# The last stage's first product in two steps of rank 32, a head's copy on VectorE, and a last row stored by tiles

**Profiler page.** One profiled execution on the slowest core, in us unless ns is written; L12 is line 12 of the kernel. 1 busy time (PEld: TensorE's weight loads), 2 busy tenths in 40 slices (PEclk: granted clock), 3 DMA queues, 4 the chain that ended last, 5 costly groups with the idle time before them and its releaser, 6 DMA issues.

```text
span 123.8 us, 2508 instructions; the slowest of 8 cores (121.7 to 123.8 us)
## 1 busy us (share of the span) xinstructions
PE 113.9 (92%) x761; PEld 83.6 (68%) x762; DVE 86.9 (70%) x348; ACT 70.3 (57%) x219; POOL 63.8 (52%) x68
## 2 busy tenths in 40 slices
PE   5998989998999699899999999999999998989891
PEld 1454666764685396676786787687678666678890
DVE  6544878656699969896778669869768796744411
ACT  3224180564135726956955865775695594995350
POOL 4234170352446983788497866498489572000400
DMA  3598999200000000000000000000000000000011
GB/s 77 95 236 151 279 351 330 105 5 0 0 0 0 3 0 5 0 0 5 0 0 5 0 0 0 5 0 3 3 0 0 5 0 0 0 0 8 0 42 42
DMA packets 3741, 5.44 MB, mean 44 GB/s; under 512 B 1134, under 2 KB 2671, under 8 KB 3728
## 3 DMA queue, kind: packets, MB, share of 16 engines
q1 hardware_dynamic: 3086, 5.02, 13.0%
q10 hardware_dynamic: 578, 0.13, 1.7%
q0 software_dynamic: 64, 0.13, 0.5%
HBM read 5.02 MB, written 0.26 MB: 43 GB/s over the span
## 4 chain that ended last, share of the span: by engine, by line
PE 73%; DVE 10%; ACT 5%; DMA 5%; issue 3%; SPq 1%; POOL 1%; DVEq 0%; ACTq 0%
PE bank L1051 10%; PE bank L1099 9%; PE bank L1067 9%; PE bank L1079 7%; PE bank L1037 6%; PE bank L1125 6%; DMA x<-in_x_dram 5%; PE bank L946 3%; PE bank L922 3%; PE bank L1084 3%; PE bank L1029 2%; PE bank L869 2%; PE bank L907 2%; PE bank L917 2%; ACT turned L776 1%
## 5 line engine op out<-in xcount | busy, mean ns | idle before, releaser
L641 POOL TENSOR_TENSOR rope_b<-rope_s,rope_tab 128x512 f32<-128x512 f32 x16 | 20.4, 1273 | 16.5 <-DVE rope_s L460 14.4
L650 POOL TENSOR_TENSOR qk<-rope_a,rope_b 128x512 f32<-128x512 f32 x15 | 19.1, 1276 | 1.2
L588 POOL TENSOR_TENSOR rstd<-var_eps,minus_half 128x2 f32<-128x2 f32 x8 | 5.9, 742 | 25.6 <-DVE var_eps L320 25.5
L776 ACT ACTIVATE turned<-bank 128x512 f32<-128x512 f32 x32 | 17.4, 595 | 2.2 <-PE bank L1084 2.0
L1051 PE MATMUL bank<-hT,w_attn 128*128 128x256 f32 x64 | 16.5, 381 | 0.0
L1067 PE MATMUL bank<-qk 64*128 64x128 f32 (+1 forms) x128 | 14.8, 350 | 1.2 <-ACT val L802 1.2
L785 ACT ACTIVATE probs<-bank,nmax 128x256 f32<-128x256 f32 x32 | 15.4, 481 | 0.0
L481 DVE CUSTOM_DVE_ANT_0 bank<-bank,causal 128x256 f32<-128x256 f32 x32 | 14.9, 466 | 0.0
L1099 PE MATMUL bank<-turned,val 128*64 128x256 f32 (+1 forms) x128 | 13.9, 338 | 0.8 <-ACT turned L776 0.8
L783 ACT ACTIVATE probs<-bank,nmax 128x128 f32<-128x128 f32 x32 | 11.8, 368 | 3.1 <-DVE nmax L481 3.1
L1099 PEld LDWEIGHTS bank<-turned,val 128*64 128x64 f32 x128 | 8.0, 136 | 8.1 <-issue 5.9
(11 more groups left out here) (119 smaller groups left out, 223.5 us busy)
## 6 DMA issues: line engine op xcount, KB each, us to landing
w_attn<-in_w_attn_dram SPq DMA_DIRECT2D x3, 512.0 KB, 6.8
wmod<-in_wmod_dram SPq DMA_DIRECT2D x4, 192.0 KB, 7.1
w<-in_w_dram SPq DMA_DIRECT2D x2, 256.0 KB, 7.7
rope_tab<-in_rope_dram SPq DMA_DIRECT2D x1, 512.0 KB, 8.0
woT<-in_woT_dram SPq DMA_DIRECT2D x1, 512.0 KB, 9.2
x<-in_x_dram SPq DMA_DIRECT2D x2, 128.0 KB, 4.3
out_dram<-x SPq DMA_DIRECT2D x2, 128.0 KB, 1.7
m_bias<-in_m_bias_dram SPq DMA_DIRECT2D x1, 130.0 KB
```

The lines of the kernel that those rows point to most:

```text
L641: pool.tensor_tensor(rope_b[:, u % 2, :], rope_s[:, u % 2, :], rope_tab[:, 2:4, :].rearrange("p a t -> p (a t)"), ALU.mult)\
L650: pool.tensor_tensor(qk[:, u % QK_DEPTH, :], rope_a[:, u % 2, :], rope_b[:, u % 2, :], ALU.add)\
L776: act.activation(turned[:, h % 4, :], turn_bank(u, side)[:, :], ACT.Copy).then_inc(turned_out, 1)
```

**Starting point.**

- time, median of 3 runs: 125.72 us (125.34 to 127.27)
- profiled execution: time, span of its slowest core: 125.64 us, 123.8 us
- TensorE matmul busy: 113.9 us (92%)
- VectorE busy: 86.9 us (70%)
- ScalarE busy: 70.3 us (57%)
- GpSimd busy: 63.8 us (52%)
- chain that ended last: TensorE, VectorE, ScalarE, DMA: 73%, 10%, 5%, 5%

**Computes.**

```python
h = _layernorm(x) * (1 + ca) + sa
x = x + ga * _L1_attn_ref(h, wq, wk, wv, wo)        # 16 heads of 64, causal
h = _layernorm(x) * (1 + cb) + sb
# low-rank feed-forward: D=128, F=512, rank 32
P = einsum('bsd,dr->bsr', h, U1)
H = gelu(einsum('bsr,rf->bsf', P, V1) + b1)
Q = einsum('bsf,fr->bsr', H, U2)
x = x + gb * (einsum('bsr,rd->bsd', Q, V2) + b2)
```

**Patch.**

`up` takes two steps. U1 is repeated four times side by side, so that one product (`reduce_up`) gives U1ᵀh on each quarter of 32 partitions; it is copied to SBUF (`hu`, ScalarE for the first row, VectorE for the second), and four products of 32 rows, each on its own quarter of the array's rows, give the four chunks. One semaphore increment of 4 follows the last of them, and the GELUs wait for it. The product U1 V1 and its copy go. The first row's reduction and the output product of unit 13 stand behind the last `turn`. The last head's turned probabilities are copied by VectorE, not by ScalarE. The first row's `down` is no longer split by the second row's transposes. The second row's `down` writes one bank for each tile; each tile is added on its own and stored by its own DMA, the second one issued by ScalarE.

```diff
-DOWN_Y = (6, 5)
+DOWN_Y = ((6, 6), (5, 7))
+HU_BANKS = (1, 4)
...
-        u1T = sb("u1T", [RANK, D])
-        v1 = sb("v1", [RANK, F])
+        u1 = sb("u1", [P, FC * RANK])
+        v1 = sb("v1", [FC * RANK, P])
+        hu = sb("hu", [FC * RANK, ROWS, T])
...
@@ sync
-            for r in range(ROWS):
-                sp.wait_ge(each["x"][r], nth("x", GELU))
-                sp.dma_start(out[:, r * NT:(r + 1) * NT, :], row_tiles(r)).then_inc(s_out, 16)
-            sp.wait_ge(s_out, 16 * ROWS)
+            sp.wait_ge(each["x"][0], nth("x", GELU))
+            sp.dma_start(out[:, 0:NT, :], row_tiles(0)).then_inc(s_out, 16)
+            sp.wait_ge(each["x"][last_row], nth("x", GELU))
+            sp.dma_start(out[:, TILES - NT:TILES - 1, :], x[:, TILES - NT:TILES - 1, :]).then_inc(s_out, 16)
+            sp.wait_ge(s_out, 16 * (ROWS + 1))
...
@@ vector
+            dve.wait_ge(turned_ps, 2 * UNITS)
+            dve.tensor_copy(turned[:, (2 * UNITS - 1) % 4, :], turn_bank(UNITS - 1, 1)[:, :]).then_inc(last_turned, 1)
             scale_heads(UNITS - 2)
             scale_heads(UNITS - 1)
...
-            for r in range(ROWS):
-                add_gated(GELU, r, bank[DOWN_Y[r]][:, 0:T])
+            add_gated(GELU, 0, bank[DOWN_Y[0][0]][:, 0:T])
+            dve.wait_ge(L[GELU]["hu_ps"][last_row], 1)
+            dve.tensor_copy(hu[:, last_row, :], bank[HU_BANKS[last_row]][:, 0:T]).then_inc(L[GELU]["hu"][last_row], 1)
+            dve.wait_ge(each["biased"][last_row], nth("biased", GELU))
+            for j in range(NT):
+                i = last_row * NT + j
+                dve.wait_ge(each["y"][last_row], nth("y", GELU) + j)
+                dve.tensor_tensor(x[:, i, :], x[:, i, :], bank[DOWN_Y[last_row][j]][:, j * P:(j + 1) * P], ALU.add)\
+                   .then_inc(each["x"][last_row], 1)
...
@@ scalar
-            act.wait_ge(uv_ps, 1)
-            act.activation(uv1[:, :], bank[5][:, :], ACT.Copy).then_inc(uv_copied, 1)
...
                 turned_to_sbuf(u, 0)
-                turned_to_sbuf(u, 1)
+                if u < UNITS - 1:
+                    turned_to_sbuf(u, 1)
...
             def gelus(r):
+                act.wait_ge(L[GELU]["up"][r], FC)
                 for c in range(FC):
-                    act.wait_ge(L[GELU]["up"][r], c + 1)
                     act.activation(hid[:, r, c, :], up_place(c), ACT.Gelu_apprx_tanh, bias=b1[:, c:c + 1]).then_inc(L[GELU]["act"][r], 1)
 
             act.activation(unused[:, :], ident[:, 0:1], ACT.Gelu_apprx_tanh)
+            act.wait_ge(L[GELU]["hu_ps"][0], 1)
+            act.activation(hu[:, 0, :], bank[HU_BANKS[0]][:, 0:T], ACT.Copy).then_inc(L[GELU]["hu"][0], 1)
             act.wait_ge(s_rank_w, 80)
             for r in range(ROWS):
                 gelus(r)
+            act.wait_ge(each["x"][last_row], nth("x", GELU) + 1)
+            act.dma_start(out[:, TILES - 1, :], x[:, TILES - 1, :]).then_inc(s_out, 16)
...
@@ tensor
-            pe.wait_ge(s_rank_w, 80)
-            low_rank(5, 0)
...
+            def reduce_up(r):
+
+                pe.wait_ge(each["h"][r], nth("h", GELU))
+                pe.matmul(bank[HU_BANKS[r]][:, 0:T], u1[:, :], hT[:, r, :], start=True, stop=True)\
+                  .then_inc(L[GELU]["hu_ps"][r], 1)
+
             def up(r):
 
-                pe.wait_ge(each["h"][r], nth("h", GELU))
+                pe.wait_ge(L[GELU]["hu"][r], 1)
+                if r > 0:
+                    pe.wait_ge(L[GELU]["act"][r - 1], FC)
                 for c in range(FC):
-                    pe.matmul(up_place(c), uv1[:, c * P:(c + 1) * P], hT[:, r, :], start=True, stop=True)\
-                      .then_inc(L[GELU]["up"][r], 1)
+                    rows = slice(c * RANK, (c + 1) * RANK)
+                    last = pe.matmul(up_place(c), v1[rows, :], hu[rows, r, :], start=True, stop=True)
+                last.then_inc(L[GELU]["up"][r], FC)
...
-                        last = pe.matmul(bank[DOWN_Y[r]][:, j * P:(j + 1) * P], hid[:, r, c, j * P:(j + 1) * P],
-                                         uv2_gated[:, r, c, :], start=(c == 0 and j == 0), stop=(c == FC - 1),
-                                         skip_group_check=True)
-                if c == FC - 1:
-                    last.then_inc(each["y"][r], 1)
+                        last = pe.matmul(bank[DOWN_Y[r][j]][:, j * P:(j + 1) * P], hid[:, r, c, j * P:(j + 1) * P],
+                                         uv2_gated[:, r, c, :], start=(c == 0 and (j == 0 or r == last_row)),
+                                         stop=(c == FC - 1), skip_group_check=True)
+                        if c == FC - 1 and (j == NT - 1 or r == last_row):
+                            last.then_inc(each["y"][r], 1)
...
@@ turn
-                if u == UNITS - 1:
-                    project_out(u - 2)
                 pe.wait_ge(inv_done, u + 1)
...
@@ weigh
-                pe.wait_ge(turned_out, 2 * u + 2)
+                pe.wait_ge(turned_out, 2 * u + (1 if u == UNITS - 1 else 2))
+                if u == UNITS - 1:
+                    pe.wait_ge(last_turned, 1)
...
             turn(UNITS - 1)
+            project_out(UNITS - 3)
+            reduce_up(0)
             weigh(UNITS - 2)
             weigh(UNITS - 1)
             project_out(UNITS - 2)
             project_out(UNITS - 1)
             up(0)
-            down(0, range(0, 2))
+            down(0)
             to_d_major(GELU, 1, halves(bank[4]))
-            down(0, range(2, FC))
+            reduce_up(1)
             up(1)
             down(1)
```

More of the change, by code:

```diff
@@ L110, in program @@
         b1 = sb("b1", [P, FC])
-        uv1 = sb("uv1", [P, F])
         uv2 = sb("uv2", [P, FC, D])
@@ L212, in program @@
             ATTEND: phase("attend", "v_ps", "v"),
-            GELU: phase("gelu", "up", "act"),
+            GELU: phase("gelu", "hu_ps", "hu", "up", "act"),
         }
@@ L217, in program @@
             sem(f"attend_{n}") for n in ("qk_ps", "swapped", "turned_cos", "turned_sin", "added_by_dve", "added_by_pool"))
+        last_turned = sem("attend_last_head_turned")
         oT_ps, oT_out, y_add = (sem(f"attend_{n}") for n in ("oT_ps", "oT", "y_add"))
@@ L284, in _ @@
             sp.dma_start(full(w2), a["w2"]).then_inc(s_w2, 16)
-            for dst, name in ((u1T, "u1T"), (v1, "v1"), (u2T, "u2T"), (v2, "v2"), (b1, "b1")):
+            for dst, name in ((u1, "u1"), (v1, "v1"), (u2T, "u2T"), (v2, "v2"), (b1, "b1")):
                 sp.dma_start(full(dst), a[name]).then_inc(s_rank_w, 16)
@@ L683, in _ @@
                     pool.wait_ge(gate_done, GELU + 1)
-                    pool.wait_ge(uv_copied, 2)
+                    pool.wait_ge(uv_copied, 1)
                     gate_down(0)
@@ L760, in _ @@
             act.activation(hm[0:RANK_MASK, :], bank[5][0:RANK_MASK, 0:T], ACT.Copy).then_inc(L[CHOOSE]["hm"][1], 1)
-            act.wait_ge(uv_ps, 2)
+            act.wait_ge(uv_ps, 1)
             act.activation(uv2[:, :, :].rearrange("p c d -> p (c d)"), bank[4][:, :], ACT.Copy).then_inc(uv_copied, 1)
@@ L949, in feed_out, with low_rank_out @@
                     last.then_inc(each["y"][r], 1)
[L951 to L957, removed]
+            def low_rank_out(b):
+                for c in range(FC):
+                    last = pe.matmul(bank[b][:, c * D:(c + 1) * D], u2T[:, c * P:(c + 1) * P], v2[:, :],
+                                     start=True, stop=True)
                 last.then_inc(uv_ps, 1)
@@ L1006, in _ @@
             pe.wait_ge(gate_copied, 8)
-            low_rank(4, 1)
-            pe.wait_ge(uv_copied, 1)
+            pe.wait_ge(s_rank_w, 80)
+            low_rank_out(4)
             reduce_h()
@@ L1012, in _ @@
             to_d_major(ATTEND, 0, halves(bank[6]))
-            pe.wait_ge(uv_copied, 2)
+            pe.wait_ge(uv_copied, 1)
             find_logits_1(1)
             find_hidden(1, 0)
+            def reduce_up(r):
+                pe.wait_ge(each["h"][r], nth("h", GELU))
+                pe.matmul(bank[HU_BANKS[r]][:, 0:T], u1[:, :], hT[:, r, :], start=True, stop=True)\
+                  .then_inc(L[GELU]["hu_ps"][r], 1)
             def up(r):
-                pe.wait_ge(each["h"][r], nth("h", GELU))
+                pe.wait_ge(L[GELU]["hu"][r], 1)
+                if r > 0:
+                    pe.wait_ge(L[GELU]["act"][r - 1], FC)
                 for c in range(FC):
-                    pe.matmul(up_place(c), uv1[:, c * P:(c + 1) * P], hT[:, r, :], start=True, stop=True)\
-                      .then_inc(L[GELU]["up"][r], 1)
+                    rows = slice(c * RANK, (c + 1) * RANK)
+                    last = pe.matmul(up_place(c), v1[rows, :], hu[rows, r, :], start=True, stop=True)
+                last.then_inc(L[GELU]["up"][r], FC)
             def down(r, chunks=range(FC)):
@@ L1223 @@
         "woT": i["L1_attn_wo"].T.reshape(PAIRS, P, D).transpose(1, 0, 2),
-        "u1T": i["L1_ffn_U1"].T,
-        "v1": i["L1_ffn_V1"],
+        "u1": np.tile(i["L1_ffn_U1"], (1, FC)),
```

(1 more changed line is left out.)

**Outcome.** New time over old: 1.0137, so slower.

| | before | after |
|---|---|---|
| time, median of 6 runs | 125.53 us (124.76 to 127.27) | 127.66 us (126.12 to 128.33) |
| ratio of undisturbed runs | 1 | 1.0137 (95%: 1.0090 to 1.0184) |
| profiled execution: time, slowest span | 125.64 us, 123.8 us | 128.33 us, 126.5 us |

The change costs 1.4%, some 1.7 us. The granted clock is the share of TensorE's full speed that it was given; a core whose mean over the whole span is under 0.99 is called low.

What follows compares the result with a forecast made beforehand. The prediction took TensorE's chain of waits at the kernel's end as the bound. Its terms +0.2, +0.55, +0.65 and -0.3 us were summed to +1.1; it forecast 126.6 us, range 125.4 to 127.4.

Steps and rivals of the forecast that it cites:

- The removed early product cost nothing.: Early 512-column product and its copy: removal gains nothing, as TensorE waits for VectorE's hidden values anyway, at 24.85 us.
- The reduction ahead of the last weighings costs 0.2 us.: Last attention weighings: a reduction of 0.45 us in front, with about 0.1 us wait for inverted sums, adds 0.2 us.
- The four quarters overlap only as neighbours, 1.1 us.: Up's four rank-32 products: not all at once, five passes of 0.22 us, so 1.1 us instead of 1.81.
- The rule read from the scores on two halves: Scores on two row halves, 0.88 us against 1.28 serial: a product's two passes follow each other, only neighbours overlap.
- If the four quarters run at once, up takes 0.5 us and the time is 125.6 us.: Strongest rival, on up: transposes then do not wait, up 0.5 us, total 125.6 us, no slower; no chance given.
- The second row's transposes wait 0.55 us behind the undivided down.: First row's GELUs start after all four products; its down ends 0.55 us after the normalised second row: +0.55 us.
- From the modulated second row to the end of down 4.5 us instead of 3.85.: Second row: reduction, VectorE copy, handovers, up, GELUs and last pair of down total 4.5 us against 3.85: +0.65 us.
- Tiled adds and half stores give 0.3 us.: Kernel's end: tiled adds shorten the 0.42 us by 0.14, half stores perhaps 0.15: -0.3 us.
- four terms: Weighings' reduction +0.2, transposes' wait +0.55, second row's chain +0.65, tiled adds and stores -0.3 us; sum +1.1 us.

**Why the prediction had the direction right, and where it was wrong.**

The main cause of the loss is the split of the first product into two steps of rank 32. With one step and everything else of the change kept, the kernel took 125.55 us, 0.9984 of the kernel before; with the two steps alone put into the kernel before, 1.0120 of it. The split lengthens the chain on every core. Together with the rest of the change it also leaves TensorE idle so often that on some cores its clock falls to half during the last product.

The chain, from rows of cores that kept their clock, in us:

| stretch | before | after | one step, rest of the change |
|---|---|---|---|
| modulation of the first row to the last attention sum | 5.47 | 5.54 | 5.09 |
| to the modulation of the second row | 3.45 | 3.71 | 3.81 |
| to the first of its last sums | 4.41 | 5.12 | 4.26 |
| last sums | 0.42 | 0.48 | 0.48 |
| total | 13.75 | 14.85 | 13.64 |

The first row's modulation starts at 107.92, 106.63 and 107.24 us in the three kernels, the last attention sum at 113.39, 112.17 and 112.33. After the last sum the span went on for 2.13 us before (123.8 less 121.67) and 2.02 after (123.5 less 121.48), so the whole is +1.10 - 0.11 = +1.0 us after.

The prediction was 126.6 us, +0.9 on its base of 125.72, with a range of 125.4 to 127.4; its own terms add up to +1.1. Measured was a ratio of 1.0137, which is 1.7 us; the median of all six runs, 127.66 us, lies above the range. Point by point:

- "The removed early product cost nothing." Nothing speaks against it: at 22 to 28 us the hidden values of VectorE still end TensorE's wait, and the product behind them starts 0.84 us after they begin, 24.41 against 23.57 (before, 25.69 against 24.85).
- "The reduction ahead of the last weighings costs 0.2 us." It cost 0.07. The reduction took 0.43 us, near the forecast, but the two weighings ran without a gap and took 1.45 us, not twice 0.87. Without the reduction that stretch is 0.38 us shorter than before, with VectorE's copy and the moved output product; the reduction takes it back.
- "The four quarters overlap only as neighbours, 1.1 us." Wrong: 0.69 to 0.76 us in the chain for the four, against 1.81 before. The rule read from the scores on two halves (whose serial time is 1.35 us at the stated rate, not 1.28) did not hold for quarters. The Trainium skill, page "TensorEngine Tiling (Array Packing)", section "Tiling Modes", says that different tiles can load weights and multiply in parallel; the trace agrees, as the four took 0.71 us together and one product alone took 0.70.
- "If the four quarters run at once, up takes 0.5 us and the time is 125.6 us." The condition of this rival was nearly met, with 0.71 us, and its time was not. It took what the up saves off the chain in full; the point on the second row below shows why less came off.
- "The second row's transposes wait 0.55 us behind the undivided down." They cost 0.26 (3.71 against 3.45). The down did end 0.53 us after the normalised row was ready (115.55 and 115.02), but the transposes started 0.16 us before that end, they had waited 0.05 us before too, and they took 0.38 us instead of 0.44.
- "From the modulated second row to the end of down 4.5 us instead of 3.85." It was 4.70 against 3.84, and this is the term that makes the loss. Before the up stand a reduction of 0.70 us (not 0.45: in a stream it took 0.43, alone 0.70) and a copy of 0.42. The up took 0.71 and not 1.1. But behind it the forecast had the wrong path, over four GELUs to the last pair of down, 2.3 us; in the trace the down group starts 0.62 us after the first GELU and then takes 2.02 us itself, 2.64 in all. In the kernel before, too, TensorE ended that stretch: up and down followed each other there without a gap. The 1.1 us saved on TensorE brought 0.48 us on the chain, the earlier start of down behind the first GELU, since the GELUs had started beside the later chunks of the long product already: 0.71 us after its start, and 0.78 after that of the short one.
- "Tiled adds and half stores give 0.3 us." They gave 0.2: the last sum ends 0.36 us after down and not 0.45, the rest 0.11 sooner.
- That the chain came to +1.0 us, near the +1.1 of the sum, is partly luck: two of its four terms were too large, by 0.42 us together, and two too low, by 0.31.
- What failed is the sum itself: it took TensorE's clock as constant. The idle times of 0.75, 0.71, 0.52 and 0.69 us come from waits such as it listed, but it priced them as waits alone. In two profiled executions of the changed kernel 5 of 16 cores went to a granted clock of 0.50 in the last down product, which then took 3.28 to 3.62 us instead of 2.02. Over all executions 26 of 88 cores were low (of the 7 low ones in the profiles 5 fell there and 2 before 20 us), in the kernel before 6 of 232. As the metric is the slowest core, such a share is enough to pay nearly every time.

With seven filler products in those idle times, 0 of 48 cores were low and the time on one chip went from 127.97 to 126.41 us, from 1.0197 to 1.0109 of the kernel before. So of the 2.0% there, about 0.9% is the clock (the two intervals allow 0.2 to 1.6%) and 1.1% the chain, whose +1.0 us by the rows is 0.8%. In the first session the two ratios, 1.0137 and 1.0115, did not separate, so the clock's share on another chip stays open.

The Trainium skill, page "TensorE: Matmul & The Clock Gate", Part 1, says that a monitor sets TensorE's clock by how busy it has recently been, to 2.4 or 1.2 GHz. The windows agree: 1.00 or 0.50, with values between where a window holds both, and the fall comes after the idle times. The same section says that the monitor runs free of the kernel's start, which would let cores with one and the same list differ; no run here shows that.

The undivided down probably has a part in the fall, though no run changes it alone. With the two steps alone put into the kernel before, no core of the profile fell in the last stage and 2 of 32 were low; there the first row's second half of down covers the wait for the second row's modulation.

**What to carry to other kernels.**

Splitting a product into two of low rank trades TensorE time for a serial pass through PSUM (the memory that TensorE writes to) and back: here 1.1 us less of TensorE in the up product against a reduction of 0.70 and a copy of 0.42 us. Ask first when the consumers start. Here they had followed the long product chunk by chunk, so a shorter one could not start them sooner. At this tail, with nothing left to cover the copy, the split lost; whether it pays where other work covers it, no run here shows. Before taking busy work out of a tail, look at the idle times that remain between the last products and at the granted clock in windows core by core: the slowest core of the profiled execution had lost its clock early, and its page showed nothing of the falls at the end.

**What the runs showed of the hardware.**

- With four idle times on TensorE of 0.75, 0.71, 0.52 and 0.69 us, and groups of products of 0.4 to 2 us between them, the clock fell to half on 5 of 16 profiled cores; with seven bf16 fillers of 512 columns in them the mean clock was 0.998 or more on all 48 cores counted. With the two steps alone put into the kernel before, the idle times were 0.75, 0.41, 0.52 and 0.69 us, and none of 8 profiled cores fell there.
- An fp32 product of 256 columns took 0.43 us in a stream and 0.70 us alone, to the point where the next engine could start. Four rank-32 products on quarters took the same 0.7 us together.
- Two weighings that took 0.87 us each with a gap between them took 1.45 us together without one.
